# A two-level seven-product down projection with its operand sums made in gate and up

### Which function is being tuned?

```python
xn = layernorm(x)
# state-space part
xp = xn @ W_in.T                                  # 2048 x 2048
dt = softplus(xp @ W_dt.T + b_dt)                 # 32 heads
a  = exp(-exp(log_A) * dt[..., None])             # 32 heads x 64
ys = scan over time of  s = a * s + xp
y1 = ys @ W_out.T                                 # 2048 x 2048
# feed-forward part, int8 weights
gate = silu((xn @ w_gate) * s_gate)               # 2048 x 8192
up   = (xn @ w_up) * s_up                         # 2048 x 8192
y2   = ((gate * up) @ w_down) * s_down            # 8192 x 2048
out  = x + y1 + y2
```

### Which lines change?

Down becomes two levels of seven products: 49 products of 4 tiles of 16 matmuls, and the final tiles are added up in float32 from two accumulators. The sums of its operands move into gate and up: on the activation side four inner sums every second group (`dve_inner`) and four outer sums of 7 x 512 every fourth group (`dve_outer123`, `dve_outer4`, through `FB` and `SO`, stored by `sp_f`), on the weight side four sums per group from int8 (`dve_wd`), stored to `t_scr`; four sums of 128 x 8192 for each of the seven outer products stay in down (`dve_wops`). Gate and up take a seven-product form with four weight sums in place of five, still 7 products of 16 matmuls for each of 64 groups, with each group a gate block and its up block. The scans leave the front: xp and dt go to DRAM, and 48 gate groups each load dt by a broadcast DMA, take its exponential on ScalarE and scan 768 tokens; the selection matmuls go. In the front, ScalarE takes half of the copies of transposes, the dt matmul lags three units, and the first unit follows after two transposes. W_out's weights are cast from DRAM to DRAM during gate and up and loaded by SyncE's queue.

```diff
+    def pe_unit(u):
+        et, seg = UNITS[u]
+        ln = SEG_LEN[seg]
+        if seg == 0:
+            TE.wait_ge(s_win[et], 16)
...
+    def pe_front():
+        TE.wait_ge(s_id, 16)
+        pe_transpose(0)
+        pe_transpose(1)
+        TE.wait_ge(s_cstg, 16)
+        for u in range(NU):
+            pe_unit(u)
+            if u == 0:
+                pe_transpose(2)
+                pe_transpose(3)
+            if u == 1:
+                pe_transpose(4)
+                pe_transpose(5)
+            for t, at_u in TR_AT.items():
+                if at_u == u:
+                    pe_transpose(t)
+            if u >= 3:
+                pe_dt(u - 3)
...
+    def pe_down():
+        for qi in range(7):
+            b = w_slots(qi)
+            set_a, set_b = 4 * (qi % 2), 4 * (1 - qi % 2)
+            for k in range(7):
+                p = 7 * qi + k
+                base = set_b if k in (1, 3, 5) else set_a
+                W = Wb[b[(0, 1, 0, 2, 0, 1, 3)[k]]]
+                if k == 0:
+                    TE.wait_ge(s_wl[b[0]], 16 * (qi + 1))
+                elif k == 1:
+                    TE.wait_ge(s_wl[b[1]], 16 * (qi + 1))
+                elif k == 2:
+                    TE.wait_ge(s_wv, 4 * qi + 2)
+                elif k == 4:
+                    TE.wait_ge(s_wv, 4 * qi + 4)
+                for t in range(4):
+                    hf = 2 * p + t // 2
...
+                    fresh = k in (0, 1, 3)
+                    for kt in range(16):
+                        inst = TE.matmul(bank(base + t), F_b[hf % 4][:, kt, (t % 2) * P:(t % 2 + 1) * P],
+                                         W[:, kt, :], start=fresh and kt == 0, stop=(kt == 15),
+                                         skip_group_check=not fresh)
+                    inst.then_inc(s_d, 1)
...
+    def dve_outer123(n):
+        VE.wait_ge(s_fin, 2 * n + 2)
+        if n:
+            VE.wait_ge(s_so[0], 32 * n)
+            VE.wait_ge(s_so[1], 16 * n)
+        VE.tensor_add(out=SO[0][:, :, :], in0=FB[0][:, 1], in1=FB[1][:, 1]).then_inc(s_fo, 1)
+        VE.tensor_sub(out=FB[0][:, 1], in0=FB[0][:, 0], in1=FB[0][:, 1]).then_inc(s_fo, 1)
+        VE.wait_ge(s_fo, 4 * n + 1)
+        VE.tensor_sub(out=SO[1][:, :, :], in0=SO[0][:, :, :], in1=FB[0][:, 0]).then_inc(s_fo, 1)
+
+    def dve_outer4(n):
+        VE.wait_ge(s_so[0], 32 * n + 16)
+        VE.wait_ge(s_fo, 4 * n + 3)
+        VE.tensor_sub(out=SO[0][:, :, :], in0=FB[1][:, 0], in1=SO[1][:, :, :]).then_inc(s_fo, 1)
...
+    def dve_gate():
         for g in range(NG):
...
+            VE.wait_ge(s_m, 14 * g + 4)
+            VE.wait_ge(s_cp, 4 * g + 1)
+            VE.tensor_add(out=sA[:, :], in0=sA[:, :], in1=pair(1)).then_inc(s_c, 1)
...
+            if g and g % 4 == 0:
+                dve_outer123(g // 4 - 1)
...
             else:
...
+                dve_wd(g)
+            if g + 1 < NG:
+                dve_ws12(g + 1)
...
+            VE.wait_ge(s_m, 14 * g + 10)
+            VE.wait_ge(s_cp, 4 * g + 4)
+            VE.tensor_add(out=sD[:, :], in0=sD[:, :], in1=pair(2)).then_inc(s_c, 1)
+            if g + 1 < NG:
+                dve_ws3(g + 1)
+            if g and g % 4 == 0:
+                dve_outer4(g // 4 - 1)
+            if 0 <= k < NS:
+                dve_scan(k)
+            if g + 1 < NG:
+                dve_ws4(g + 1)
+            if g and g % 4 == 0:
+                dve_wd(g)
+            if g % 4 == 0 and g:
+                VE.wait_ge(s_f0, 32 * (g // 4))
+            if g % 4 == 2 and g > 2:
...
+            VE.wait_ge(s_g, 2 * g + 2)
+            VE.wait_ge(s_c, 3 * g + 2)
+            VE.scalar_tensor_tensor(out=fb_out(g, 1), in0=two(sD), scalar=sup[:, g:g + 1],
+                                    in1=two(g2), op0=ALU.mult, op1=ALU.mult).then_inc(s_f, 1)
+            VE.wait_ge(s_m, 14 * g + 14)
+            VE.tensor_add(out=sB[:, :], in0=sB[:, :], in1=pair(2)).then_inc(s_c, 1)
+            VE.wait_ge(s_c, 3 * g + 3)
+            VE.scalar_tensor_tensor(out=fb_out(g, 0), in0=two(sB), scalar=sup[:, g:g + 1],
+                                    in1=two(sA), op0=ALU.mult, op1=ALU.mult).then_inc(s_f, 1)
+            if g % 2 == 1:
+                dve_inner(g // 2)
...
+    def dve_wops(qi, which):
+        b = w_slots(qi)
+        if which == 0:
+            VE.wait_ge(s_wl[b[2]], 16 * (qi + 1))
+            VE.wait_ge(s_wl[b[3]], 16 * (qi + 1))
+            VE.tensor_sub(out=Wb[b[2]][:, :, :], in0=Wb[b[3]][:, :, :],
+                          in1=Wb[b[2]][:, :, :]).then_inc(s_wv, 1)
+        elif which == 1:
+            VE.wait_ge(s_d, 28 * qi + 4)
+            VE.wait_ge(s_wv, 4 * qi + 1)
+            VE.tensor_add(out=Wb[b[0]][:, :, :], in0=Wb[b[2]][:, :, :],
+                          in1=Wb[b[0]][:, :, :]).then_inc(s_wv, 1)
+        elif which == 2:
...
+    def pool_wo(i):
+        q, e = i // 4, i % 4
+        GP.dma_start(out=wo_scr[q, :, 4 * e:4 * e + 4, :], in_=woT[q, :, 4 * e:4 * e + 4, :]
+                     ).then_inc(s_woc, 16)
+
+    def pool_W(qi, role):
+        slot = w_slots(qi)[role]
+        inner = (0, 2, 1, 3)[role]
+        m = ORD_Q[qi]
+        if qi:
+            GP.wait_ge(s_d, 28 * (qi - 1) + (20, 24, 28, 28)[role] - (4, 4, 4, 0)[role])
+        src = {0: wd[0, 0], 1: wd[1, 0], 2: wd[1, 1], 3: t_scr[3], 4: t_scr[0], 5: t_scr[1],
+               6: t_scr[2]}[m]
+        GP.dma_start(out=Wb[slot][:, :, :].rearrange("p k c -> p (k c)"),
+                     in_=src[inner].rearrange("p k c -> p (k c)")).then_inc(s_wl[slot], 16)
...
+    def sp_scan_loads(k):
+        et, c = k // 3, k % 3
+        if k == 0:
...
+        else:
+            SY.wait_ge(s_scan, k)
+        for j in range(2):
+            h = 2 * et + j
+            SY.dma_start(out=a_s[64 * j:64 * j + 64, :],
+                         in_=dt_scr[h:h + 1, c * SL:(c + 1) * SL].broadcast_to([64, SL])
+                         ).then_inc(s_asl, 16)
+        if k:
+            SY.wait_ge(s_ysd, 16 * k)
+        SY.dma_start(out=xs[:, :], in_=xp_scr[et, :, c * SL:(c + 1) * SL]).then_inc(s_xsl, 16)
...
+        for g in range(NG):
+            sp_wraw(g)
+            if g == 1:
+                sp_dt(4)
+            if 0 <= g - SG0 < NS:
+                sp_scan_loads(g - SG0)
+            if g % 4 == 2:
+                sp_f(g // 4, 0)
+            if g and g % 4 == 0:
+                for m in (1, 3, 4, 6, 5, 2):
+                    sp_f(g // 4 - 1, m)
+        SY.wait_ge(s_woc, 16 * 16)
+        SY.wait_ge(s_ysd, 16 * NS)
+        SY.wait_ge(s_m, 14 * 63 + 2)
+        sp_wo(0)
+        SY.wait_ge(s_m, 14 * 63 + 4)
+        sp_ysT(0)
```

More of the change, by code:

```diff
@@ L15 @@
 ALU = mybir.AluOpType
+AX = mybir.AxisListType
 P = 128
@@ L30, with w_slots, outs_before, out_tile @@
 BASE = 16512
[L33 to L75, removed]
+UNITS = [(0, 0), (1, 0), (0, 1), (1, 1)]
+for _e in range(2, NE):
+    UNITS += [(_e, 0), (_e, 1)]
+for _s in (2, 3, 4):
+    UNITS += [(_e, _s) for _e in range(NE)]
+NU = len(UNITS)
+SEG_LEN = (256, 512, 512, 512, 512)
+SEG_OFF = (0, 256, 768, 1280, 1792)
+SEG_END = [max(u for u in range(NU) if UNITS[u][1] == s) for s in range(5)]
+TR_AT = {6: 14, 7: 18, 8: 22, 9: 26, 10: 33, 11: 36, 12: 39, 13: 42, 14: 46, 15: 49, 16: 52, 17: 55}
+X_AT = {6: 2, 7: 6, 8: 10, 9: 14, 10: 21, 11: 24, 12: 27, 13: 30, 14: 34, 15: 37, 16: 40, 17: 43}
+SP_AT = {0: 34, 1: 38, 2: 53, 3: 69}
+NS = 48
+SG0 = 2
+SL = 768
+ORD_Q = (0, 1, 5, 6, 3, 4, 2)
+ORD_R = (0, 1, 5, 6, 4, 3, 2)
+OUT_Q = {1: (0, 0), 4: (1, 0), 5: (1, 1), 6: (0, 1)}
+BLK = {1: (0, 0), 4: (1, 1), 5: (1, 0), 6: (0, 1)}
+BO = (0, 1, 2, 3, 6, 7, 4, 5)
+def w_slots(qi):
+    b = [0, 1, 2, 3]
+    for _ in range(qi):
+        b = [b[2], b[0], b[1], b[3]]
+    return b
+def outs_before(qi, k, t):
+    n = 16 * sum(1 for x in OUT_Q if x < qi)
+    if qi in OUT_Q:
+        n += 4 * sum(1 for x in (1, 4, 5, 6) if x < k)
+        if k in (1, 4, 5, 6):
+            n += t
+    return n
+OUTS = [(qi, k, t) for qi in range(7) if qi in OUT_Q for k in (1, 4, 5, 6) for t in range(4)]
+def out_tile(o):
+    qi, k, t = OUTS[o]
+    (T0, N0), (ti, ni) = OUT_Q[qi], BLK[k]
+    return T0 * 1024 + ti * 512 + t * P, N0 * 1024 + ni * QW
 def build_nc():
@@ L164, in build_nc @@
[L164 to L167, removed]
+    X22 = at("X22", 49152, [P, 8, HT], F16)
+    T1 = at("T1", 65536, [P, 8, HT], F16)
+    T2 = at("T2", 81920, [P, 8, HT], F16)
+    T4 = at("T4", 98304, [P, 8, HT], F16)
+    T3 = X12
+    win_b = [at(f"win{et}", 65536 + 4096 * et, [P, NK * P], BF16) for et in range(NE)]
+    Xw = at("Xw", 131072, [P, 16, 256], F16)
@@ new lines, in build_nc @@
+    mxb = at("mxb", 206848, [P, P, 2], F32)
+    sA = at("sA", 114688, [P, HT], F32)
+    sB = at("sB", 118784, [P, HT], F32)
+    sD = at("sD", 122880, [P, HT], F32)
+    g2 = at("g2", 126976, [P, HT], F32)
+    wr = [at(f"wr{i}", 131072 + 8192 * i, [P, 4, 8, P], F16) for i in range(2)]
+    wop = at("wop", 147456, [P, 4, 8, P], F16)
```

(339 more changed lines are left out.)

1078 lines of the change are left out of this document (404 added, 674 removed).

### What did one profiled run look like?

The page is one execution under the profiler, slowest core; times in us unless marked ns, Lnnn a source line. Parts: engine busy times, 40 slices in busy tenths (PEclk is TensorE's granted clock), DMA queues, the critical chain, the costliest instruction groups (busy, mean ns, idle before and its releaser), DMA issues.

```text
span 3032.1 us, 34749 instructions; the slowest of 8 cores (3018.9 to 3032.1 us)
## 1 busy us (share of the span) xinstructions
PE 2905.1 (96%) x13504; PEld 1306.5 (43%) x13504; DVE 1530.3 (50%) x1710; ACT 443.8 (15%) x528; POOL 88.8 (3%) x169
## 2 busy tenths in 40 slices
PE   4978988999999999999999999979999999999999
PEld 3523333444444444444444444434444444444444
DVE  3345566656565665656566565623211455514544
ACT  3333422121211112121111212100000000000000
POOL 1010001000000000000000000000000000000000
PEclk9988999999999999999999999999999999999999
DMA  9313214243343424334342433489977688976875
GB/s 208 91 25 81 49 21 101 67 90 82 75 92 79 91 66 91 79 78 91 80 91 66 90 77 80 90 193 239 266 241 256 238 279 266 290 265 238 284 252 172
DMA packets 201120, 425.33 MB, mean 140 GB/s; under 512 B 10432, under 2 KB 133440, under 8 KB 180608
## 3 DMA queue, kind: packets, MB, share of 16 engines
q1 hardware_dynamic: 175664, 313.92, 38.5%
q0 software_dynamic: 25296, 109.19, 13.3%
HBM read 297.38 MB, written 100.66 MB: 131 GB/s over the span
## 4 chain that ended last, share of the span: by engine, by line
PE 92%; DVE 4%; DMA 2%; issue 1%; ACT 1%; DVEq 0%; SPq 0%; ACTq 0%
PE ps L362 51%; PE ps L419 25%; PE ps L296 7%; PE ps L393 6%; DVE xp L598 2%; DMA xt<-x_full 1%; DMA xb<-x_full 1%; PE ps L261 1%; PE ps L240 1%; ACT ab L471 0%; PE ps L276 0%; ACT xn L437 0%; DVE stat L540 0%; DVE xpbf L571 0%; DVE B L714 0%
## 5 line engine op out<-in xcount | busy, mean ns | idle before, releaser
L419 PE MATMUL ps<-B,F 128*128 128x512 bf16 x3584 | 775.7, 380 | 5.9 <-DVE B L714 5.9
L362 PE MATMUL ps<-X,wop 128*128 128x512 f16 x3072 | 685.1, 379 | 1.1 <-ACT ab L471 1.1
L419 PEld LDWEIGHTS ps<-B,F 128*128 128x128 bf16 x3584 | 350.9, 98 | 430.5 <-issue 9.0
L362 PEld LDWEIGHTS ps<-X,wop 128*128 128x128 f16 x3072 | 300.0, 98 | 363.6 <-issue 3.0
L296 PE MATMUL ps<-X,win 128*128 128x512 f16 x1024 | 256.1, 399 | 0.0
L393 PE MATMUL ps<-wo,ysT 128*128 128x512 bf16 x1024 | 224.6, 383 | 19.5 <-DMA wo<-woT 14.5
L362 PE MATMUL ps<-SA,wop 128*128 128x512 f16 x1024 | 233.3, 381 | 4.8 <-DVE wop L620 4.8
L362 PE MATMUL ps<-X,wr 128*128 128x512 f16 x1024 | 232.0, 379 | 0.0
L362 PE MATMUL ps<-SD,wop 128*128 128x512 f16 x1024 | 232.0, 379 | 0.0
L362 PE MATMUL ps<-SC,wr 128*128 128x512 f16 x1024 | 231.5, 379 | 0.0
L648 DVE TENSOR_TENSOR s4b<-s4b,ps 128x1024 f32<-128x1024 f32 x64 | 78.2, 1221 | 263.0 <-PE ps L362 263.0
(11 more groups left out here) (92 smaller groups left out, 1776.6 us busy)
## 6 DMA issues: line engine op xcount, KB each, us to landing
F<-f_scr SPq DMA_DIRECT2D x56, 2048.0 KB, 9.9
wr<-wgu POOLq DMA_DIRECT2D x64, 1024.0 KB, 5.5
f_scr<-fop SPq DMA_DIRECT2D x32, 1792.0 KB, 13.8
raw<-wd SPq DMA_DIRECT2D x80, 512.0 KB, 10.5
xb<-x_full SPq DMA_DIRECT2D x18, 1024.0 KB, 6.2
xt<-x_full SPq DMA_DIRECT2D x64, 256.0 KB, 8.1
r_scr<-ot SPq DMA_DIRECT2D x64, 256.0 KB, 6.6
B<-wd POOLq DMA_DIRECT2D x16, 1024.0 KB, 14.1
```

The costliest lines, as they stand in the source:

```text
L362: inst = TE.matmul(bank(bk + h), lhs[:, kt, :], rhs[:, kt, h * 512:(h + 1) * 512], start=bool(first) and kt == 0, stop=(kt == 7), skip_gro ...
L419: inst = TE.matmul(bank(tp), Ft[:, kt, off:off + P], B_b[b % 2][kt // 16][:, kt % 16, :], start=(kt == 0 and st not in (1, 3, 5)), stop=(k ...
```

### How fast was the old version?

| what | value |
|---|---|
| median of 3 timed runs | 3042.57 us (3033.92 to 3507.56) |
| the profiled execution, span of its slowest core | 3032.1 us (cores 3018.9 to 3032.1) |
| PE (matmul) busy | 2905.1 us, 96% |
| DVE (VectorE) busy | 1530.3 us, 50% |
| ACT (ScalarE) busy | 443.8 us, 15% |
| POOL (GpSimd) busy | 88.8 us, 3% |
| granted TensorE clock, means of the cores | 0.986 to 0.988 of full speed |
| bytes moved by DMA | 425.33 MB, mean 140 GB/s |

### What was expected?

The prediction took TensorE to bound the kernel. Its terms, minus 97 plus 20, minus 90, minus 20, plus 100 us, with a possible gain at the front's head, gave about 87 to 120 us less: 2930 us, between 2830 and 3015.

### Did it help?

Faster: a run takes 2.8% less time than it did.

The changed kernel took 2950.91 us (median of 4 runs, the lowest 2947.73) against 3038.62 us before, a ratio of 0.9715 with a 95% interval of 0.9693 to 0.9737: about 88 us or 2.9% less. The profiled execution's slowest core, core 4, had a span of 2948.1 us against 3032.1 us; its other cores lay between 2907.3 and 2939.4 us.

What follows compares the result with a forecast made beforehand.

Steps and rivals of the forecast that it cites:

- Down, forecast 77 us less: In down, 448 fewer matmuls at 0.216 us save 97 us, against plus 20 us for late weight blocks.
- The allowance: In down, plus 20 us over six seams, for each outer product's last weight block loading late and two sums following.
- Front, forecast 90 us less: In the front, TensorE's idle time and low clock shrink with scans, exponentials and 80 selection matmuls gone: minus 90 us.
- Gate and up, forecast 100 us more: In gate and up, same matmuls, but late outer sums stall TensorE about 7 us, 15 times: plus 100 us.
- The stall foreseen: In every fourth group of gate and up, the fourth sum awaits the third 896 KB store; TensorE stalls about 7 us.
- Seam and W_out, forecast 20 us less: At the seam to W_out, 19 us idle and a clock of 0.86; weights already cast come sooner: minus 20 us.
- a gain at the head of the front: At the head of the front, some further time may be saved, within a total of about 87 to 120 us less.

### Why was the prediction right in its time and half right in its reasons?

**Main cause.** The kernel became 88 us faster because down has 448 matmuls fewer and because the scans left the front, which together gave 158 us on the slowest core (69.2 and 88.6); it gave 74 us of that back in gate and up (66.5) and in W_out (7.3), where transfers came late behind a burst of six 896 KB stores in SyncE's queue. The gain in the front and both losses were tried on the chip; that of down is read from the two traces.

**Down, forecast 77 us less: 69 less.** It was worked out as 448 matmuls at 0.216 us, 97 us, less 20 us for weight blocks that come late. PE's busy time there fell from 775.7 to 683.2 us, 92.5 us. The allowance was near in size (23 us) and wrong in its reason: in this trace TensorE never waited for a weight block. It waited 19.8 us in 8 waits for activation operands loaded from DRAM, against 5.9 us of waits before, and the work after its last matmul took 14.4 us in place of 5.0 us.

**Front, forecast 90 us less: 89 less, and for the reason given.** With nothing but selection matmuls, exponentials and scans left out of the kernel before, its front ended at 340.7 us instead of 435.8. TensorE was idle 47 us less there and busy 41 us less, with fewer matmuls and a clock of 0.97 in place of 0.94. What the change did besides gave nothing: the first unit of the front starts at 24.9 us instead of 49.9 us, but the last matmul on the warm-up tokens starts at 149.6 us against 142.4 us, and the old order of the front, without scans, ends 6 us sooner than the new one (347.2 us), with the same idle time and a higher clock (1.00 against 0.97).

**Gate and up, forecast 100 us more: 66.5 more on the slowest core.** The stall foreseen, the fourth outer sum waiting until the third store lands and TensorE about 7 us behind, stands in the trace: 14.88 us from issue to landing and 6.3 us of wait in the window shown. But TensorE waited so in 11 groups, not 15, and mostly for a shorter time: 34.0 us in all. In eight of them (32.4 us) VectorE had stood before that store, and three of these alone make 21.5 us. A second wait that was not foreseen adds 22.4 us: the int8 weights of the next group are loaded behind the same stores, VectorE stands before them (122.6 us), and the product sum that TensorE needs stands behind VectorE. TensorE was idle for 56.3 us in place of 9.0 us, 47.3 us more, and busy for 19.2 us more at a clock of 0.98 instead of 1.00: together the 66.5 us. On this core the clock was lower in the stretches with waits: between 653 and 755 us TensorE was busy 88 of 102 us at 0.92, between 1775 and 1877 us, with no scans left and no waits, 102 of 102 at 1.00. That waits are all that lowers it is not shown: on core 2 it stood at 0.97 between 1060 and 1160 us, where TensorE was busy 100 of 100 us.

The single awaited store was too narrow a cause. With that store sent first, the wait for it went from gate and up, and the kernel lost all its gain (3027 to 3049 us); with the int8 sums put later as well, TensorE waited 79 us behind ScalarE, which stood before the dt load (2978 to 2989 us). With the same stores spread over four groups, one or two behind the loads of each group and the awaited one first, gate and up took 1575.6 us and the kernel 2901 us. So it is the burst; neither VectorE's work, which stayed at 1014 us, nor the bytes, which stayed the same, had to shrink. Whether it acts through the order in SyncE's queue or by filling the DMA engines is not separated. The page "DMA: Bandwidth & Descriptors" of the Trainium skill says, under "Queues, rings and completion order", that on each DMA engine the descriptors of a queue are consumed in ring order; the trace is in line with it, with a 256 KB load issued at 1007.6 us behind the stores and used only at 1021.4 us (7.8 us to landing is the median of such loads). But a load in GpSimd's queue, issued at 1005.05 us, took 13.8 us as well, and 7.5 us after the burst, and from 980 to 1021.4 us the mean busy share of the DMA engines was 1.07 (0.54 from 1030 to 1078 us): the queue's order alone does not account for it.

**Seam and W_out, forecast 20 us less: 7 more. This step failed.** The seam is the passage from gate and up to W_out. The forecast reckoned with the weights, cast ahead, and forgot that the last set of outer sums runs in the first tiles of W_out. TensorE waited 25.8 us there for VectorE's sums of tiles, with the clock at 0.95: 11.2 us because VectorE stood 32.4 us before a store of that set, and 13.9 us because a load of x was issued late, behind a store whose issue took SyncE 22.09 us. With that set's stores and fourth sum spread over tiles 10 to 30, the stage took 217.9 us without a wait, at a clock of 1.00, 26 us less than before the change, and the kernel 2914 and 2925 us. So the 20 us reckoned were to be had, and this one set of stores cost some 33 us (250.8 less 217.9, of two cores).

**The sum.** The errors of gate and up (33 us too dear) and of the seam (27 us too cheap) cancelled; that was luck. The terms add up to 87 us less, 2956 us; the forecast of 2930 us took off some 25 us more for a gain at the head of the front, which did not come, and was 21 us from the time measured. A right sum does not show that its terms are.

**What stays open.** How much of the remaining 20 us or so of waits in down goes with the order of its loads was not tried, nor both repairs in one kernel. The stores were not tried in a queue other than that of the loads, which would tell the order in the queue from full DMA engines. Why the cores differ (2907 to 2948 us with the same program) was not tried; on core 2 the waits in gate and up are 16.6 us, on core 4 56.4 us. Nor is it known why the clock of core 2 was below 1.00 in stretches without waits.

### What carries over to other kernels?

When operand sums and their stores move into a stage that has idle time, look at the transfers that carry them, not only at the engine's busy share: here a burst of stores delayed the loads issued behind it, and one in another queue too, and whoever waits for such a load holds up all that stands behind in its own program. Spread the stores, and issue a group's loads ahead of them. If one wait in such a queue is cured and the time grows, list the transfers issued behind it before curing the next one; and follow the last set of a pipelined job into the stage after it.

### What did the runs show of the hardware that was not expected?

Issuing a transfer is not always short. On SyncE's queue, core 2 of the kernel with the first store sent first (start us, us, instruction):

```profile
998.22 5.50 SPq L1058 DMA_DIRECT2D f_scr<-SO  x1
1003.81 12.08 SPq L1041 DMA_DIRECT2D t_scr<-wt  x1
1015.95 0.69 SPq L1044 DMA_DIRECT2D wraw<-wd  x1
```

The issue of a 512 KB store took 12.08 us behind the burst, where the same line takes 0.36 us elsewhere (at 1007.17 us of the changed kernel). Its data were ready at 1003.2 us. So SyncE itself stands, and the load after it is not even issued until then. In the first tiles of W_out of the changed kernel the issue of a 256 KB store took 22.09 us.
